# A convolution, a layer norm and a low-rank layer on eight cores: the first large product as seven half-size block products

### Which function is being tuned?

```python
K = _s4_kernel(Lambda, p, q, B, Ct, step, L)                 # L = 4096
y = irfft(rfft(u, 2L) * rfft(K, 2L))[..., :L] + D[0] * u      # causal convolution along 4096
x = layernorm(u + y)                                          # u: (8, 2048, 4096)
W_eff = (U_top * relu(S_top * alpha + beta)) @ Vh_top + (U_tail * S_tail) @ Vh_tail \
        + (U_tail_r * S_tail_r * relu(D)) @ R @ Vh_tail_r
out = layernorm(x + x @ W_eff.T + bias)
```

### What was edited?

V is taken as four 2048 x 2048 blocks (a11, a12, a21, a22) and x as four blocks of 2048 x 512 (feature halves by column halves). The four blocks of the result are formed from seven block products in place of eight. Each of the 16 steps j makes seven products of 16 matmuls of 128x512 into four banks, three of which take a second product on top of the first after the first has been read. The five block sums of x (X0, V1, V6, X2, V7) and, for each j, the five sums of weight blocks (w1, w2, the new a21, w2 again, the new a12) are bf16 additions on DVE; the two plain blocks X1 and X3 are copied by ScalarE; the results are put together by DVE and ScalarE in fp32 scratch (m3, vv). The convolution's result is now written over u, in pairs of chunks; x is stored to DRAM (XD) and comes back for the residual of the second product. The ring of weights has six slots. The normalizing and storing of the first pass's output has moved from the second pass's first product into its second product. Small factors that shared memory with the new scratch go out to DRAM and back once.

```diff
--- before.py
+++ after.py
+M3, M1, M2, M6, M4, M5, M7 = range(7)
+W1, W2, W6, W5, W7 = range(5)
...
+    Cr = sb("Cr", 128, 24 * TOK, BF16)
+    cc = sb("cc", 128, 2432, BF16)
...
+    m3 = cc[:, 0:1024].bitcast(F32)
+    vv = cc[:, 1024:2048].bitcast(F32)
+    V1, V6, V7 = Cr[:, 0:8192], Cr[:, 8192:16384], Cr[:, 16384:24576]
+    sqb = [Cr[:, 20480 + 2048 * i:22528 + 2048 * i].bitcast(F32) for i in range(2)]
...
+    ostg = [Cr[:, 22528:24576].bitcast(F32), cc[:, 0:2048].bitcast(F32)]
...
+            for j in range(16):
+                for b in ("a11", "a22", "a12", "a21"):
+                    if j and b == "a11":
+                        g.wait_ge(pP, p1(p, j - 1, M1))
+                    elif j and b == "a22":
+                        g.wait_ge(dW, dw(p, j - 1, W5))
+                    elif j and b == "a12":
+                        g.wait_ge(pP, p1(p, j - 1, M6))
+                    elif j:
+                        g.wait_ge(pP, p1(p, j - 1, M4))
+                        g.wait_ge(dW, dw(p, j - 1, W7))
+                    elif p:
+                        g.wait_ge(pP, p2(0, 31, 0, 1))
+                    slot, _ = LOAD[p, j, b]
+                    o, h = BLK[b]
+                    g.dma_start(out=wsl(slot), in_=IN["V"][16 * o + j, :, h * 2048:(h + 1) * 2048]
+                                ).then_inc(sW[slot], 16)
...
+            for k in range(NCH):
+                s.wait_ge(dT, 32 * p + k + 1)
+                s.dma_start(out=XD[k, :, :], in_=ch(u, k)).then_inc(sXs, 16)
...
+            for k in range(3):
+                s.dma_start(out=xstg[k], in_=XD[k, :, :]).then_inc(sXl[k], 16)
...
+            for k in range(NCH):
+                s.wait_ge(dY, 64 * p + 2 * k + 2)
+                if k + 3 < NCH:
+                    s.dma_start(out=xstg[k % 3], in_=XD[k + 3, :, :]).then_inc(sXl[k % 3], 16)
+                if p == 0:
+                    if k >= 4:
+                        s.wait_ge(sYs[k % 4], 16 * (k // 4))
+                    s.dma_start(out=YD[k, :, :], in_=ch(B, k)).then_inc(sYs[k % 4], 16)
+                else:
+                    s.wait_ge(dO, k + 1)
+                    s.dma_start(out=OUT0[k, :, :], in_=ostg[k % 2]).then_inc(sOs[k % 2], 16)
+                    if k + 2 < NCH:
+                        s.dma_start(out=ystg[k % 2], in_=YD[k + 2, :, :]).then_inc(sYl[k % 2], 16)
...
-            for rc in range(NCH):
-                if rc >= 3:
-                    t.wait_ge(aT1, 64 * p + 2 * (rc - 3) + 2)
-                for h in range(2):
-                    N = 128 * p + 2 * rc + h
-                    t.wait_ge(sW[N % NW], 16 * (N // NW + 1))
-                    for tb in range(2):
-                        for i in range(16):
-                            w0 = (N % NW) * 2048 + i * 128
-                            m = t.matmul(bank(2 * (rc % 3) + tb), W[:, w0:w0 + 128],
-                                         cht(x, 16 * h + i, tb), start=(h == 0 and i == 0),
-                                         stop=(h == 1 and i == 15), skip_group_check=True)
-                        m.then_inc(pP, 1)
+            def product(slot, b, mov, first, last, ready=None):
+                for i in range(16):
+                    if ready and i % 4 == 0:
+                        t.wait_ge(ready[0], ready[1] + i // 4 + 1)
+                    m = t.matmul(b, W[:, slot * 2048 + i * 128:slot * 2048 + i * 128 + 128],
+                                 mov[:, 512 * i:512 * i + 512], start=(first and i == 0),
+                                 stop=(last and i == 15), skip_group_check=True)
+                m.then_inc(pP, 1)
+            for j in range(16):
+                sl = slots(BASE[p], j)
+                bA, bB, bC, bD = [bank(4 * (j % 2) + i) for i in range(4)]
...
+                t.wait_ge(sW[sl["a11"]], LOAD[p, j, "a11"][1])
+                if j >= 2:
+                    t.wait_ge(dE, de(p, j - 2, E_Q2))
+                product(sl["a11"], bA, X0, True, False, dx[0])
+                t.wait_ge(dW, dw(p, j, W1))
+                if j >= 2:
+                    t.wait_ge(aE, ae(p, j - 2, E_B1))
+                product(sl["w1"], bB, V1, True, False, dx[1])
+                t.wait_ge(dW, dw(p, j, W2))
+                product(sl["w2"], bC, X1, True, False, ac[0])
+                t.wait_ge(dW, dw(p, j, W6))
+                product(sl["a21"], bD, V6, True, True, dx[2])
+                t.wait_ge(sW[sl["a22"]], LOAD[p, j, "a22"][1])
+                t.wait_ge(dE, de(p, j, E_Z))
+                product(sl["a22"], bC, X2, False, True, dx[3])
+                t.wait_ge(dW, dw(p, j, W5))
+                t.wait_ge(aE, ae(p, j, E_M3))
+                product(sl["w2"], bA, X3, False, True, ac[1])
+                t.wait_ge(dW, dw(p, j, W7))
+                t.wait_ge(aE, ae(p, j, E_M1))
+                product(sl["a12"], bB, V7, False, True, dx[4])
...
+                            if oc == 0 and h == 0 and tb == 0 and i == 15:
+                                t.wait_ge(dE, de(p, 15, E_11))
...
+                v.wait_ge(pX, 32 * p + (k | 1) + 1)
+                v.scalar_tensor_tensor(ch(u, k), ch(u, k), D1[:, 0:1], ps[k % 3][:, :], OP.mult, OP.add
                                        ).then_inc(dT, 1)
...
+            def block_sums(out, a, b, op):
+                for g in range(4):
+                    v.tensor_tensor(quad(out, g), four(u, a[0] + 4 * g, a[1]), four(u, b[0] + 4 * g, b[1]), op
+                                    ).then_inc(dX, 1)
+            def weight_sum(out, a, b, op):
+                v.tensor_tensor(wsl(out), wsl(a), wsl(b), op).then_inc(dW, 1)
...
+            def w_1(j):
+                sl = slots(BASE[p], j)
+                v.wait_ge(sW[sl["a11"]], LOAD[p, j, "a11"][1])
+                v.wait_ge(sW[sl["a22"]], LOAD[p, j, "a22"][1])
+                if j:
+                    v.wait_ge(pP, p1(p, j - 1, M5))
+                elif p:
+                    v.wait_ge(pP, p2(0, 31, 0, 1))
+                weight_sum(sl["w1"], sl["a11"], sl["a22"], OP.add)
+            def w_2_6(j):
+                sl = slots(BASE[p], j)
+                v.wait_ge(sW[sl["a21"]], LOAD[p, j, "a21"][1])
+                if j:
+                    v.wait_ge(pP, p1(p, j - 1, M7))
+                elif p:
+                    v.wait_ge(pP, p2(0, 31, 1, 1))
+                weight_sum(sl["w2"], sl["a21"], sl["a22"], OP.add)
+                v.wait_ge(dW, dw(p, j, W2))
+                weight_sum(sl["a21"], sl["a21"], sl["a11"], OP.subtract)
+            def w_5_7(j):
+                sl = slots(BASE[p], j)
+                v.wait_ge(sW[sl["a12"]], LOAD[p, j, "a12"][1])
+                weight_sum(sl["w2"], sl["a11"], sl["a12"], OP.add)
+                v.wait_ge(dW, dw(p, j, W5))
+                weight_sum(sl["a12"], sl["a12"], sl["a22"], OP.subtract)
...
+            def z_p(j):
+                bA, bB, bC, bD = [bank(4 * (j % 2) + i) for i in range(4)]
+                v.wait_ge(aE, ae(p, j, E_M3))
+                v.wait_ge(pP, p1(p, j, M2))
+                v.tensor_tensor(m3, m3, bC, OP.subtract).then_inc(dE, 1)
+                v.wait_ge(dE, de(p, j, E_Z))
+                v.wait_ge(aE, ae(p, j, E_M1))
+                v.scalar_tensor_tensor(vv, m3, Scol[:, 16 + j:17 + j], vv, OP.mult, OP.add).then_inc(dE, 1)
+            def r_22(j):
+                v.wait_ge(pP, p1(p, j, M6))
+                v.wait_ge(dE, de(p, j, E_P))
+                raw_done(16 + j)
+                v.scalar_tensor_tensor(cht(u, 16 + j, 1), bank(4 * (j % 2) + 3), Scol[:, 16 + j:17 + j], vv,
+                                       OP.mult, OP.add).then_inc(dE, 1)
+            def q_(j):
+                v.wait_ge(aE, ae(p, j, E_21))
+                v.tensor_tensor(m3, m3, bC, OP.add).then_inc(dE, 1)
+                v.wait_ge(dE, de(p, j, E_Q))
+                v.wait_ge(aE, ae(p, j, E_12))
+                v.tensor_tensor(m3, m3, bA, OP.subtract).then_inc(dE, 1)
+            def r_11(j):
+                v.wait_ge(aE, ae(p, j, E_B1))
+                v.wait_ge(dE, de(p, j, E_Q2))
+                raw_done(j)
+                v.scalar_tensor_tensor(cht(u, j, 0), m3, Scol[:, j:j + 1], vv, OP.mult, OP.add
+                                       ).then_inc(dE, 1)
+            X0, X1, X2, X3 = [quarter(x, i) for i in range(4)]
+            v.wait_ge(dT, 32 * p + 32)
+            block_sums(X0, (0, 1), (16, 1), OP.subtract)
+            block_sums(V1, (0, 0), (16, 1), OP.add)
+            w_1(0)
+            block_sums(V6, (0, 0), (0, 1), OP.add)
+            w_2_6(0)
+            block_sums(X2, (16, 0), (0, 0), OP.subtract)
+            v.wait_ge(dX, 20 * p + 16)
+            v.wait_ge(aC, 8 * p + 8)
+            v.wait_ge(pTd, p + 1)
+            v.wait_ge(sXs, 512 * p + 512)
+            add_square(1)
+            add_square(2)
+            z_p(0)
+            v.wait_ge(pP, p1(p, 0, M2))
+            w_5_7(0)
+            for n in (3, 4, 5):
+                add_square(n)
+            v.wait_ge(dV, 31 * p + 5)
```

(183 more changed lines are left out.)

272 lines of the change are left out of this document (153 added, 119 removed), and 2 rows, old and new, of the table DV_K.

### Where does the old version spend its time?

The page is one execution under the profiler, slowest core; times in us unless marked ns, Lnnn a source line. Parts: engine busy times, 40 slices in busy tenths (PEclk is TensorE's granted clock), DMA queues, the critical chain, the costliest instruction groups (busy, mean ns, idle before and its releaser), DMA issues.

```text
span 2178.7 us, 24179 instructions; the slowest of 8 cores (2171.8 to 2178.7 us)
## 1 busy us (share of the span) xinstructions
PE 2089.6 (96%) x9772; PEld 966.3 (44%) x9772; DVE 560.5 (26%) x779; ACT 318.0 (15%) x488; POOL 170.1 (8%) x325
## 2 busy tenths in 40 slices
PE   4899999999999999999999999999999999999992
PEld 3444444444444444444444444444444444444452
DVE  5144111000002222222217455510001222222233
ACT  3221222111100000000030222210100000000013
POOL 3000000000000111110100000000000000000000
PEclk9799999999999999999999999999999999999996
DMA  9131444444445556556530698854444444444419
GB/s 171 22 49 20 77 75 75 76 77 78 75 72 101 108 111 114 109 111 114 99 63 10 139 192 192 192 98 78 72 75 76 74 72 78 74 72 78 71 38 288
DMA packets 65227, 204.92 MB, mean 94 GB/s; under 512 B 7255, under 2 KB 7513, under 8 KB 64985
## 3 DMA queue, kind: packets, MB, share of 16 engines
q0 software_dynamic: 46080, 151.02, 42.2%
q1 hardware_dynamic: 18878, 51.31, 7.2%
q10 hardware_dynamic: 160, 1.05, 0.2%
HBM read 312.40 MB, written 41.94 MB: 163 GB/s over the span
## 4 chain that ended last, share of the span: by engine, by line
PE 94%; DMA 2%; DVE 2%; issue 1%; ACT 1%; DVEq 0%; ACTq 0%; SPq 0%
PE ps L464 41%; PE ps L498 41%; PE ps L429 1%; PE ps L451 1%; PE ps L493 1%; DMA OUT<-B 1%; PE ps L421 1%; PE ps L424 1%; PE ps L381 1%; PE ps L376 1%; PE ps L382 1%; PE ps L419 1%; PE ps L377 1%; DMA tmp<-tan 1%; PE ps L390 1%
## 5 line engine op out<-in xcount | busy, mean ns | idle before, releaser
L498 PE MATMUL ps<-B,W 128*128 128x512 bf16 x2048 | 452.6, 379 | 1.4 <-ACT B L936 1.4
L498 PE MATMUL ps<-A,W 128*128 128x512 bf16 x2048 | 452.6, 379 | 1.1 <-ACT A L936 1.1
L464 PE MATMUL ps<-A,W 128*128 128x512 bf16 x2048 | 442.5, 379 | 0.0
L464 PE MATMUL ps<-B,W 128*128 128x512 bf16 x2048 | 442.5, 379 | 0.0
L498 PEld LDWEIGHTS ps<-B,W 128*128 128x128 bf16 x2048 | 200.3, 98 | 243.3 <-issue 1.9
L498 PEld LDWEIGHTS ps<-A,W 128*128 128x128 bf16 x2048 | 200.3, 98 | 243.0 <-issue 1.6
L464 PEld LDWEIGHTS ps<-A,W 128*128 128x128 bf16 x2048 | 200.2, 98 | 242.4 <-issue 1.4
L464 PEld LDWEIGHTS ps<-B,W 128*128 128x128 bf16 x2048 | 200.2, 98 | 242.4 <-issue 1.4
L816 DVE TENSOR_TENSOR A<-ps,A 128x512 bf16<-128x512 f32 x64 | 44.3, 692 | 430.9 <-PE ps L498 430.9
L816 DVE TENSOR_TENSOR B<-ps,B 128x512 bf16<-128x512 f32 x64 | 44.3, 692 | 430.6 <-PE ps L498 430.6
L219 POOL DMA_DIRECT2D W<-V x128 | 67.6, 530 | 1036.5 <-PE ps L464 934.3
(11 more groups left out here) (279 smaller groups left out, 1035.1 us busy)
## 6 DMA issues: line engine op xcount, KB each, us to landing
W<-V POOLq DMA_DIRECT2D x128, 512.0 KB, 6.2
W<-U POOLq DMA_DIRECT2D x128, 512.0 KB, 6.2
OUT<-Z SPq DMA_DIRECT2D x32, 512.0 KB, 6.5
OUT<-B SPq DMA_DIRECT2D x32, 512.0 KB, 18.4
A<-u POOLq DMA_DIRECT2D x32, 256.0 KB, 27.5
YD<-B SPq DMA_DIRECT2D x32, 256.0 KB, 6.9
B<-u POOLq DMA_DIRECT2D x32, 256.0 KB, 7.4
Z<-YD SPq DMA_DIRECT2D x32, 256.0 KB, 7.9
```

The source lines that it names most:

```text
L464: m = t.matmul(bank(2 * (rc % 3) + tb), W[:, w0:w0 + 128], cht(x, 16 * h + i, tb), start=(h == 0 and i == 0), stop=(h == 1 and i == 15), s ...
L498: m = t.matmul(o, W[:, w0:w0 + 128], cht(u, 16 * h + i, tb), start=(h == 0 and i == 0), stop=(h == 1 and i == 15), skip_group_check=True)
```

### How fast was the old version?

| | before |
|---|---|
| median of 2 runs | 2180.75 us (2179.92 to 2181.59) |
| the profiled execution's own time | 2180.61 us |
| its span, slowest core (core 1) | 2178.7 us |
| spans of the 8 cores | 2171.8 to 2178.7 us |
| granted TensorE clock, core 1 | 0.982 of full speed |
| busy: PE, DVE, ACT, POOL | 2089.6, 560.5, 318.0, 170.1 us |
| share of PE in the chain that ended last | 94% |
| DMA engines | 204.92 MB, mean 94 GB/s |

### What was expected?

TensorE was taken to bound the kernel through both products. 2180.75 - 110.6 + 6 (step 0) + 8 (pairwise wait) + 2 (seams) + 4 (end) = 2090, plus 4 for unseen waits: 2094 us, range 2078 to 2128.

### Faster or slower?

Change in run time: -4.0%.

| | before | after |
|---|---|---|
| median time | 2180.95 us (8 runs) | 2093.57 us (9 runs) |
| ratio after / before | | 0.9597, 95% interval 0.9585 to 0.9608 |
| span of the profiled execution, slowest core | 2178.7 us (core 1) | 2092.2 us (core 6) |
| granted TensorE clock of that core | 0.982 | 0.979 |
| busy: PE, DVE, ACT, POOL | 2089.6, 560.5, 318.0, 170.1 us | 1978.9, 926.2, 367.7, 169.2 us |

The medians of before come from runs beside the changed kernel, so they differ a little from the first table. In some executions of either kernel the cores of a die had a lower granted clock and took longer (in one of the changed kernel cores 0 to 3 stood at 0.81 and the time was 2478.26 us); the ratio and its interval leave these out.

What follows compares the result with a forecast made beforehand.

Steps and rivals of the forecast that it cites:

- the prediction's first step: First product: 256 fewer matmuls a pass, so 512 x 216 ns = 110.6 us leave the path, the whole gain.
- That DVE keeps up: First product's steps: DVE has 15 to 21 us of work in a step of 24.2 us, so little is given back.
- a bf16 sum of 2048 columns: DVE's sums: between 0.96 and 2.44 us each, near the low end likelier because every operand is bf16.
- slow sums: Sums at 2.44 us: DVE needs some 66 us for step 0, TensorE stands 25 to 30 us a pass, 2144 us.
- the later steps have slack: First product's steps: rings of banks and weights leave each sum several us of slack; order binds only in step 0.
- Step 0: Start of each first product: DVE's 38 us up to V7 just fit into 14 + 24 us; 3 us a pass, with step 1's start.
- The pairwise wait: Convolution: two DVE operations of 1.28 us must fit into 14 matmuls; 4 us a pass.
- The end: Kernel's end: stores already fill the DMA engines and the first pass's last output stores now precede them; 4 us.
- the seams: Between the kernel's stages: 2 us added.
- unseen waits: Inside the steps: 4 us added for waits the prediction did not see.

### Why was the prediction right in the whole and off in its terms?

**The cause.** The first product of each pass makes 1792 large matmuls where it made 2048, and TensorE bounds it. That 512 fewer matmuls at 216 ns are worth 110.6 us was the prediction's first step, and it held: with an eighth product put back into every step, and all else of the change left in, the kernel took 2193.94 us, 1.0066 of the kernel before, against 0.9597 for the change. At equal matmuls the change is a loss of 14 us; the gain of 87 us is theirs. (In the changed kernel itself the rest costs 24 us, as below: the longer steps with the eighth product hide part of it.)

**That DVE keeps up.** The prediction bounded a bf16 sum of 2048 columns by 0.96 and 2.44 us and held the low end likelier. Its 38 us of DVE work up to V7 come out at 1.22 us a sum, though, and not at 0.96, which with 25 sums would give some 32 us. The sum measured 1.22 us. The forecast that slow sums would lengthen DVE's work in step 0 to some 66 us and take the gain below 2% came out in its chain and somewhat low in its cost: with both kinds of sums at 2.29 us that chain took 65.6 us, the first product 29.4 and 29.9 us more a pass where 25 to 30 had been said, and the kernel 2153.02 us, 1.2% under the kernel before and 62 us over the changed one, where the forecast had 50. The forecast that the later steps have slack held too: slowing the 160 sums of weights added 171 us to DVE's work and 17 us to the kernel, and TensorE stood for none of them from 300 to 600 us, where it was busy for 299.92 us. The Trainium skill ("VectorE: DVE Perf Modes", side-by-side table) gives about 1224 ns for the doubled mode on such operands; the trace, with 1220 and 1222 ns, agrees.

**Step 0 was mis-sized.** The prediction put 3 us a pass on step 0 and the start of step 1, saying that DVE's 38 us up to V7 just fit into the 14 + 24 us that TensorE has for its small matmuls and step 0. The first product should have become 55.3 us shorter and fell short of that by 5.9 and 5.3 us in the two passes. The 38.9 us of DVE's chain were right; what failed is the view that a chain which just fits costs little, and that the two totals may be laid side by side. TensorE starts its small matmuls 2.8 us before DVE starts its first sum (190.5 and 193.3 us), and it needs V7 quarter by quarter from the start of the seventh product on, not at the end of the step: without waits it would be there at 225.4 us by this kernel's own times, and the first quarter is ready at 228.8. It also needs the sums one after another, so it waits 2.1 us for the result read from the third bank, up to 1.3 us for V7, and 1.4 us for a sum of weights in step 1. With DVE's five additions of squares in step 0 cut to 8 of 1024 columns, 5 x 1.05 us off its work and 4.0 us off its way to V7 (it now waits for ScalarE's squares), the kernel took 2087.71 us, about 6 us less; on a core whose clock stayed full the first products of the two passes became 9.2 us shorter together, and 4.5 us on the slowest core, whose clock went down to 0.81 for a while. With the result of the third bank read earlier and DVE's work left as it was, the 2.1 us came back as waits before the sixth and seventh product (0.85 us, and 2.6 in place of 1.3), and the time did not change.

**The pairwise wait was mis-sized.** In the convolution DVE now starts on a chunk only when both chunks of its pair are done on TensorE. The prediction gave 4 us a pass for this, because two operations of 1.28 us must fit into the pair's 14 matmuls (3.02 us). But the chunks share three buffers in turn: when a pair is done, TensorE has only the six matmuls of the next chunk (1.30 us) to do before it needs the first buffer of the old pair, and DVE needs 1.28 us and the hand-overs on both sides. A pair takes 3.42 us, 0.40 too long, 15 times a pass: 6.0 us, and the convolutions came out 5.2 and 6.0 us longer. The same wait put alone into the kernel before cost 13.7 us (interval 10 to 17) in the two passes together.

**The end and the seams.** The prediction added 4 us at the end, for stores of the first pass's output that now come late, 2 for seams and 4 for unseen waits. From the first turn on TensorE to the end the traces show 65.2 us before and 65.7 after, and for the second product of pass 1, with the normalizing moved into it, 461.1 and 460.1: next to no cost. The start, the seams and the end together came to 1.7 us. So 6 + 8 + 2 + 4 + 4 = 24 us were given back in the forecast and 11.2 + 11.2 + 1.7 = 24.1 us in the traces. In step 0 and the convolution it was 8.4 us too low, and in the end, the seams and the unseen waits 8.3 us too high. That 2094 us came so close to 2093.57 is luck: these errors cancelled.

### What carries over to other kernels?

Where TensorE bounds a product and DVE is three quarters idle, trading one matmul in eight for bf16 sums pays in full in the steady steps (24.2 us for 112 matmuls): what the first product loses it loses in steps 0 and 1, where the sums have no earlier step to hide behind. Cost such a first step as a chain of the slower engine with the moment at which each piece is needed, not as two totals side by side, and judge a wait in it by what bounds the piece after it: taking away one that is not the last only moves it. When operations are released in pairs over a ring of three buffers, compare one operation and its hand-overs with the work of one chunk, not two with two.

### What did the runs show of the hardware?

A sum of two bf16 tensors of 2048 columns takes 1.22 us as tensor_tensor and 2.29 us as scalar_tensor_tensor with the factor 1.0, on the same operands and with every tensor in bf16.

In the changed kernel TensorE's granted clock fell after the wait of 2.1 us in pass 0, on 4 of the 8 cores (0, 5, 6 and 7): on core 6 a window at 0.53, close to its 1.2 GHz level, in which nine matmuls took 3.6 us.

```profile
220.50:224.10 3.60, 3.60 (x9) 1.27 (x10) 3.50 (x4) 0.71 (x1) 1.06 (x2) 0.53 0.05 5
```

It cost next to nothing: on the cores where it fell the 1.3 us of waiting for V7 were gone, and the first product of pass 0 took 395.3 to 396.3 us on them and 395.6 to 396.8 us on the four whose clock stayed full. In pass 1 the same place had a wait of 1.7 us on core 6 and no fall.

With the squares of step 0 shortened, the clock of cores 0 to 5 went below full speed for some us in steps 0 and 1, on core 4 to 0.81 with TensorE busy from 220 us on and its clock falling at 232. What sets this off was not tried. The Trainium skill ("TensorE: Matmul & The Clock Gate", part 1) states that a current limit holds a die at 13/16 of the full clock once three of its cores run dense matmuls, and advises to reckon with that rate for sustained all-core work. 0.81 is that share, and these short stretches agree with it, though cores 6 and 7 of the same die as core 4 stayed at 1.00. The large products of the profiled execution do not: in windows over the later steps of the first product and over the second one, in both passes (300 to 590, 620 to 1050, 1260 to 1560 and 1600 to 2010 us), all eight cores of the changed kernel ran at a granted clock of 1.00, 216 ns for 512 columns, and there the measurement decides.
